# Local attention: the power of the norms in two halves, queries before keys

### What is the reference?

```python
def l2norm(t):
    return t / jnp.clip(jnp.linalg.norm(t, axis=-1, keepdims=True), 1e-12)

qkv = h @ wqkv                       # 8 heads of 64 for q, k and v
q = l2norm(q) * qs
k = l2norm(k) * ksc
q, k = rotary_xpos(q, k)
o = local_attention(q, k, v)         # windows of 64, the window before and the own
x = x + o @ wo
```

### Which lines change?

The one power of 16 numbers per token becomes two powers of 8: that of the queries' norms in a stage of its own ahead of the scaling of the queries, and that of the keys' norms in a stage of its own between the two scalings. GpSimd's program so has 16 more stages per sample, and the order string of each of the four engines is written anew; for ScalarE, TensorE and VectorE it differs in a few places around the local layers.

```diff
 TURNS = {
     "gpsimd": (1,
-        "0010011010010011101001011101000010011111101000000111111010100010010001111110100000011111101001101001"
-        "10100110010100111000101011010101100101"),
+        "0010011010010011101001011101000000010001111111111010000000000111111111101010000100010000011111111110"
+        "1000000000011111111110100110100110100110010100111000101011010101100101"),
...
@@ loc_gpsimd @@
                     pool_done(pool, pool.tensor_scalar(rr, rr, 1e-24, 1.0, ALU.max, ALU.mult))
-                    pool_done(pool, pool.tensor_tensor(rr, rr, minus_half[:, 0:16], ALU.pow))
                 for part in range(2):
+                    for s in (yield start + 9 + 1.5 * part + 8.5 * t):
+                        r8 = loc_buf(s)[6 + t][:, part * 8:(part + 1) * 8]
+                        pool_done(pool, pool.tensor_tensor(r8, r8, minus_half[:, 0:8], ALU.pow))
                     for s in (yield start + 9.5 + 1.5 * part + 8.5 * t):
                         b = loc_buf(s)
                         dst, rr = b[3 + part], b[6 + t]
```

More of the change, by code:

```diff
@@ L80 @@
     "gpsimd": (1,
-        "0010011010010011101001011101000010011111101000000111111010100010010001111110100000011111101001101001"
-        "10100110010100111000101011010101100101"),
+        "0010011010010011101001011101000000010001111111111010000000000111111111101010000100010000011111111110"
+        "1000000000011111111110100110100110100110010100111000101011010101100101"),
     "scalar": (2,
-        "1001011100100100110000101111010010010111100100110010100111010100010111100110100010111100000110011101"
+        "1001011100100100110001010111010010010111100100110010100111010100010111100110100010111100000110011101"
         "0010010111100100110010100111010100010111100110100000000000000000011111111111111111110000000000101001"
@@ L87 @@
         "0111011110111011100100010010001100110011001101111010001110100000000000000111111010111111111111000000"
-        "0000011111101111011101011010000000000000000001111110101111111111110000000000011101111010111110111010"
+        "0001001111110111111001011010000000000000000001111110101111111111110000000000011101111010111110111010"
         "0100110110010110100101"),
     "tensor": (2,
-        "0011110000010101101000101000101100100101101101001010111100111010011010101000010011001010110101010010"
+        "0011110000010101101001010000101100100101101101001010111100111010011010101000010011001010110101010010"
         "1011110011101101011100001010011000010011001001011011010010101111001110100110101010000100110010101101"
@@ L94 @@
         "1000100000100010010010100100110110010011011001001101101110111111110110111111110101000000011000000110"
-        "1010110101101100110110010110010111010101010010100011000001001000100010010010100100110110010011011001"
-        "0011011011101111111101101111111101010000000110000001101010110101110101010110010110111010110101111101"
+        "1010110101101100110110010110010111010101010010100011000001100000100010010010100100110110010011011001"
+        "0011011011101111111101101111111101010000000110000001101010110101110101011100101010111101011110101101"
         "0100110000011000000000011010101101011011001101100101100101110101110110111100101010100110101100101011"
@@ L99 @@
     "vector": (4,
-        "0000010100011110110110101100110010010110110110010010010011110000110011110100101010011011010001111100"
+        "0000010100011110110110101100110010010110110110010010010011110000110110110100101010011011010001111100"
         "1100010100111001001010110101010001111100010100111010101010010010010100111011001110010010100110110100"
@@ L103 @@
         "1111101011111111000001110011010100110101101001010000100110001000110001010010100000000011111111111100"
-        "1011111111100000101101101100110101101001010000100110001000110001010010100000000011111111111100101111"
-        "1111100001110101110001100001110000100001000101001010000000001111111111110010111111111000001110011001"
+        "1011111111100000101101101100110101101001010000100110001000110001010010100000000011111111111101011111"
+        "1111000010110101110001100001110000100001000101001010000000001111111111110010111111111000001110011001"
         "01010000111110100011011001111010011001110101000110110100"),
```

### What does the profiler show before the change?

The page is one execution under the profiler, slowest core; times in us unless marked ns, Lnnn a source line. Parts: engine busy times, 40 slices in busy tenths (PEclk is TensorE's granted clock), DMA queues, the critical chain, the costliest instruction groups (busy, mean ns, idle before and its releaser), DMA issues.

```text
span 8503.2 us, 98076 instructions
## 1 busy us (share of the span) xinstructions
PE 5850.2 (69%) x39554; PEld 4072.0 (48%) x39554; DVE 4952.5 (58%) x9769; ACT 2675.4 (31%) x4124; POOL 1670.0 (20%) x1806
## 2 busy tenths in 40 slices
PE   1679736796367964679646786467864688646886
PEld 0457424564245742456424564245642456424554
DVE  5663566635766356664566645765457654576545
ACT  0324313343133331333313333133331333313333
POOL 3220132101421014210142101421013210132101
PEclk9899868898689986899868997689976899768998
DMA  2000000000000000000000000000000000000000
GB/s 82 1 1 1 1 2 1 1 1 1 2 1 1 1 2 2 1 1 1 1 2 1 1 1 1 2 1 1 1 1 2 1 1 1 3 1 1 1 1 2
DMA packets 20358, 27.64 MB, mean 3 GB/s; under 512 B 4416, under 2 KB 16576, under 8 KB 19520
## 3 DMA queue, kind: packets, MB, share of 16 engines
q1 hardware_dynamic: 19904, 21.37, 0.7%
HBM read 19.27 MB, written 2.10 MB: 3 GB/s over the span
## 4 chain that ended last, share of the span: by engine, by line
PE 54%; DVE 31%; ACT 8%; POOL 4%; issue 2%; SPq 0%; DMA 0%; DVEq 0%; POOLq 0%; ACTq 0%
PE psum L412 6%; PE psum L988 5%; PE psum L1426 5%; PE psum L1444 5%; PE psum L724 4%; PE psum L1059 3%; PE psum L779 3%; PE psum L394 3%; DVE maxima L878 3%; ACT arena L681 2%; PE psum L1027 2%; PE psum L1090 2%; POOL rstd L372 2%; PE psum L801 2%; DVE arena L463 2%
## 5 line engine op out<-in xcount | busy, mean ns | idle before, releaser
L371 POOL TENSOR_SCALAR rstd<-mv 128x2 f32<-128x2 f32 (+3 forms) x496 | 101.6, 205 | 5869.9 <-DVE mv L358 3561.8
L394 PE MATMUL psum<-ident,tok 128*128 128x128 f32 x416 | 112.5, 362 | 929.6 <-DVE tok L501 521.1
L681 ACT ACTIVATE arena<-psum 128x1024 f32<-128x1024 f32 (+1 forms) x512 | 497.1, 971 | 454.7 <-PE psum L801 454.4
L1207 DVE RECIPROCAL arena<-psum 128x256 f32<-128x256 f32 x256 | 449.2, 1755 | 291.5 <-PE psum L1059 291.5
L878 DVE TENSOR_REDUCE maxima<-psum 128x4 f32<-128x1024 f32 (+1 forms) x512 | 571.4, 1149 | 43.1 <-PE psum L752 41.7
L988 PE MATMUL psum<-L0f_wqkv,arena 128*128 128x512 f32 x768 | 459.6, 746 | 143.6 <-DVE arena L1185 109.1
L394 PEld LDWEIGHTS psum<-ident,tok 128*128 128x128 f32 x416 | 55.0, 172 | 1013.5 <-DVE tok L501 531.8
L1426 PE MATMUL psum<-arena,L1f_w 128*128 128x256 f32 x2048 | 524.3, 380 | 0.0
L1444 PE MATMUL psum<-arena,L1f_w 128*128 128x256 f32 x2048 | 522.2, 379 | 0.0
L372 POOL TENSOR_TENSOR rstd<-rstd,minus_half 128x2 f32<-128x2 f32 (+3 forms) x528 | 494.5, 937 | 44.2 <-POOL rstd L371 0.2
L1465 ACT ACTIVATE arena<-psum 128x512 f32<-128x512 f32 x512 | 305.6, 597 | 564.7 <-PE psum L1444 563.4
(11 more groups left out here) (367 smaller groups left out, 13454.7 us busy)
## 6 DMA issues: line engine op xcount, KB each, us to landing
L1f_w<-in_L1f_w SPq DMA_DIRECT2D x2, 2048.0 KB, 10.3
tok<-in_x SPq DMA_DIRECT2D x16, 128.0 KB, 2.2
out<-resid SPq DMA_DIRECT2D x16, 128.0 KB, 1.8
L0f_wqkv<-in_L0f_wqkv SPq DMA_DIRECT2D x2, 768.0 KB, 5.1
place<-in_place SPq DMA_DIRECT2D x1, 1536.0 KB, 7.5
L3b_dec<-in_L3b_dec SPq DMA_DIRECT2D x1, 768.0 KB, 7.8
L0f_w<-in_L0f_w SPq DMA_DIRECT2D x2, 341.0 KB, 5.7
L0a_w<-in_L0a_w SPq DMA_DIRECT2D x2, 256.0 KB, 3.2
```

The costliest lines, as they stand in the source:

```text
L394: last = pe.transpose(psum[s][:, b * BANK + i * P:b * BANK + (i + 1) * P], src(s, i), w["ident"][:])
L681: act.activation(p, src, ACT.Exp, scale=a.scale).then_inc(*sig("exp_done", s).up())
L1207: dve_done(dve, dve.reciprocal(r, o[:, 1]))
```

### How long did it take before?

| what | before |
|---|---|
| median of 3 runs | 8511.56 us (8504.41 to 8524.49) |
| profiled execution's own time | 8504.99 us, span 8503.2 us |
| busy: TensorE / VectorE / ScalarE / GpSimd | 69% / 58% / 31% / 20% of the span |
| chain of waits, by engine | PE 54%, DVE 31%, ACT 8%, POOL 4% |
| granted TensorE clock, mean | 0.838 |
| matmul of q, k, v (line 988) | 768 of them, mean 746 ns, shortest 592 ns |

### Did it help?

New time over old: 0.9903, so faster.

With the change the kernel takes 8429.97 us (median of 4 runs, 8424.28 to 8431.76); before, it takes 8508.9 us in the same comparison. The ratio is 0.9903, with a 95% interval of 0.9886 to 0.992: 79 us faster, against a forecast of 29 us. The profiled execution took 8424.28 us, its span 8422.5 us.

The account below looks back on a forecast made before the run. It took no engine as full, the local layer hanging on a chain from sums of squares through GpSimd's power and scaling to TensorE's transposes. 8511.6 - 29 gave about 8482 us, range 8435 to 8525 us.

Parts of the forecast that it names:

- The term of 29 us for the split: Local layers: TensorE waits 64 times for a scaling; half of them, 32, shorten by 0.9 us each, 29 us saved.
- the keys' delay: Local layers: keys with early rotation come about 0.3 us later, paid by few matmuls finding the clock higher.
- The rival for slower: Late keys and queued normalisations hold TensorE 1.5 us in each of 32 passes, clock falls, near 8560 us; chance 0.19.

### Why was the prediction wrong?

**The main cause lies outside what it counted.** The change was read as one of local attention: a shorter way to the scaled queries, with the order strings adapted to it. The kernel is 79 us faster (8508.9 to 8430.0 us), and the larger part comes from new orders in the second expert layer and in the differential attention of the third block: with those alone, and local attention untouched, the kernel took 8457.0 us against 8514.8 us beside it, 58 us less. The new order around the first local layer gives another 26.5 us, by difference: with all new orders and the power left whole the kernel took 8430.5 us, 84 us less than the 8514.8. The split itself is worth nothing on top of that (8430.0 us with it; the ratios are 0.9901 without and 0.9903 with it). The failed step is the first one, that the sum has one term, GpSimd's power; the diff's other half, the strings, was given no time at all, and two of the three places where they change do not occur in the forecast. Nor does what the sum counted happen in the full change, at the first place that it was read from: TensorE starts on the scaled queries 6.96 us after the sums of squares, against 6.88 us before, because the new order has it transpose the other slot's normalised tokens first.

**What the new order of the third block does.** In the differential attention VectorE adds the maxima to one slot's queries ahead of the other slot's division, and not behind it. Before, that addition was ready to run 2.5 us before it ran, TensorE waited 1.71 us for it and fell to 1.2 GHz, and from the first slot's division to the second's it took 19.2 us; after, 13.7 us at full clock. All eight rounds are alike, so this one stretch is 44.5 us shorter over the run (153.9 us in sum before, 109.4 after). With TensorE's and ScalarE's new orders but VectorE's old one the kernel took 8519.9 us: without VectorE's order none of the gain is left. That run put back two moves of VectorE at once, the addition and one normalisation; that it is the addition is read from TensorE's wait of 2.16 us on it, not from a run of its own. Whether VectorE's order alone, without TensorE's and ScalarE's, would give the gain was not measured.

**The term of 29 us for the split.** It assumed that at 32 waits TensorE gets the queries 0.9 us sooner and that all work behind them moves up as much. The 32 is half of 64 waits, 107 us, which are idle time of the weight loads; the matmuls behind them waited 32 times, 59.0 us, and after the change 16 times, 22.5 us. The first half is right: in the kernel with the split alone the queries came 0.74 us sooner at the first place. (It had thought up to 1.2 us possible; the other slot's small power ahead of the scaling took 1.21 us there, beside a rotation, in place of 0.70.) The second is wrong. The keys' power now stands behind the scaling of the queries, the keys came 0.7 us later, and TensorE has to transpose them before it starts the other slot's matmuls of q, k and v; those started 10.21 us after the sums of squares in both kernels. The forecast had set the keys' delay at 0.3 us and called it paid; there it ate the gain whole, because of what stands behind the keys in TensorE's order.

**A time that fits is not a cause.** With the split alone the kernel did get 32 us faster (8483.2 against 8514.8 us), close to the 29 us. But in its trace the two local sublayers together grew by 4.8 us, and 18 of the 23 us that the profiled execution saved lie in stretches that were not changed (9.2 in the second block's attentions, 8.5 in the second expert layer and the third block); some 10 more lie in what is left of the kernel. In the second block the same matmuls ran at a higher clock in five rounds of eight; what saved time elsewhere is not shown. With the new orders of the expert layer and the third block in, the split took the kernel from 8457.0 to 8468.2 us.

**What the two local changes do together.** The new order around the first local layer has VectorE make the other slot's normalisation earlier, so that that slot's matmuls of q, k and v wait for GpSimd's small power behind the power of the queries, and no longer for the keys. There the shorter power helps: those matmuls start 8.8 us after the sums of squares with the order alone, 8.0 us with the split too, and the first local sublayer shrinks by 49.9 us over the profiled execution in place of 30.5. In that execution the second local sublayer gives it back: the first of its two layers took 86.5 us in five rounds of eight before, and 91.5 us or more in all eight after. Why the clock falls differently there is not settled, nor is it shown that the split is the reason, since other executions of the full change had another mean clock (0.845 against 0.839) and nearly the same time. With the power whole again in that sublayer the 86.5 us came back in six rounds, and the kernel still took 8427.7 us.

**The rival for slower** had the late keys and a lower clock holding TensorE longer. Both were seen, the keys 0.7 us late with the split alone, and the lower clock in the second local sublayer of the full change (+31.5 us in the profiled execution, 0.83 in place of 0.90 in a round of its first layer), but against gains that the sum did not have. The range, 8435 to 8525 us, missed by 5 us because it was drawn around one term.

### What carries over to other kernels?

Where a change also rewrites the order of the programs, compare the instruction lists of every engine first, and give each place that moved its own term, however far from the change's name it lies. An operation that is made sooner is worth what the work behind it moves up: follow the engine's order past it to the next wait, here the keys. Before a saving is put down to an edit, look whether the trace has it in the stretch that was edited; where matmuls run at two clocks, 10 to 30 us of 8500 come and go elsewhere.

### What did the runs show of the hardware?

Stretches jump between two lengths as the granted clock does. The same six matmuls of q, k and v behind an idle time of some 6 us in the second local sublayer, before and after, in the fourth round:

```profile
3585.25 4.26 PE L988 MATMUL psum<-L0f_wqkv,arena 128*128 128x512 f32 x6 [6.26 <-DVE arena L1185]
```
```profile
3546.19 5.49 PE L988 MATMUL psum<-L0f_wqkv,arena 128*128 128x512 f32 x6 [6.06 <-DVE arena L1187]
```

In the first the single matmuls go from 1.06 to 0.59 us within the six, in the second they stay at 1.06 us (the first of each six shows 1.22), and the first layer of that sublayer takes 86.5 us at a granted clock of 0.90 or 91.6 us at 0.83. Of the 768 matmuls of line 988 before, 442 took 0.59 us and 162 took 1.06 us. The Trainium skill (TensorE: Matmul & The Clock Gate, Part 1) lists two states for the clock, 1.2 and 2.4 GHz, and states that activity releases the throttle; the trace agrees, with 1.06 and 0.59 us.

GpSimd and VectorE hold each other up in the local layer. A power of 8 takes 1.63 us at best and 2.09 us at worst, one of 2 mostly 0.70 us but 1.21 us beside VectorE's sum of two SBUF tiles (line 1185 before), and that sum 0.69 us or, beside a scaling on GpSimd, 1.56 us. GpSimd's spans in a profile are rough, so these are sizes, not rates. The Trainium skill (SBUF — State Buffer, "SBUF: two separate sides") states that the two share a pair of ports as an exclusive lock, taken by a VectorE operation with two SBUF inputs against a GpSimd operation that reads SBUF; the long ones here are such pairs in the timelines, each beside the other engine's operation. No run took the overlap away.
